# Converting the turned attention probabilities on other engines, in an attention and MLP kernel

**Profiler page.** How to read it: one execution, slowest core, us unless ns; L and a number is a source line. 1 busy time by engine, 2 the same in 40 slices (tenths; PEclk the granted TensorE clock), 3 DMA queues, 4 the chain that set the end, 5 groups by cost and what they waited for, 6 DMA issues and landing times.

```text
span 1558.4 us, 25672 instructions
## 1 busy us (share of the span) xinstructions
PE 1526.5 (98%) x8368; PEld 1328.7 (85%) x8368; DVE 1317.3 (85%) x2820; ACT 1130.2 (73%) x2516; POOL 962.2 (62%) x1208
## 2 busy tenths in 40 slices
PE   7999999999999999999999999999999999999997
PEld 6878888888888888888888888888888877888885
DVE  6888888888888888888888888888888878788888
ACT  5777787777777877787777777777777875555553
POOL 2667666766676667666766676667566754454444
PEclk9999999999999999999999999999999999999999
DMA  8455555556554645464546554655566541111100
GB/s 288 86 87 89 85 119 89 89 89 119 96 98 88 118 88 89 89 116 88 89 89 121 90 103 82 122 89 88 99 119 128 103 126 41 42 41 51 45 15 27
DMA packets 458629, 144.81 MB, mean 93 GB/s; under 512 B 435456, under 2 KB 449792, under 8 KB 458496
## 3 DMA queue, kind: packets, MB, share of 16 engines
q1 hardware_dynamic: 458496, 143.18, 47.7%
HBM read 25.70 MB, written 8.39 MB: 22 GB/s over the span
## 4 chain that ended last, share of the span: by engine, by line
PE 49%; DVE 23%; ACT 15%; issue 7%; DMA 3%; POOL 1%; SPq 0%; DVEq 0%; ACTq 0%
PE ring L791 24%; PE ring L865 8%; PE ring L1442 7%; ACT probs L512 6%; PE out_ps L879 5%; DVE probs L700 5%; DVE pT_lo L687 4%; PE out_ps L1466 3%; ACT half_hi L476 3%; DVE kT_lo L673 3%; ACT kT_hi L458 2%; ACT zT_hi L458 2%; DVE v_lo L673 2%; DVE probs L706 1%; DMA turned_hi<-half_hi 1%
## 5 line engine op out<-in xcount | busy, mean ns | idle before, releaser
L421 POOL TENSOR_TENSOR half_lo<-probs,half_hi 128x512 f16<-128x512 f32 (+3 forms) x512 | 507.7, 1022 | 18.4 <-DMA turned_lo<-half_lo 15.7
L415 POOL TENSOR_SCALAR probs<-probs,row_inv 128x512 f32<-128x512 f32 (+3 forms) x512 | 265.0, 537 | 405.7 <-DVE row_inv L709 405.7
L512 ACT ACTIVATE probs<-probs,neg_max 128x512 f32<-128x512 f32 (+3 forms) x512 | 284.6, 556 | 271.4 <-DVE neg_max L706 270.7
L706 DVE CUSTOM_DVE_ANT_0 probs<-probs,key_rel 128x512 f32<-128x512 f32 (+3 forms) x512 | 264.8, 536 | 56.6 <-DVE probs L700 2.0
L700 DVE TENSOR_SCALAR probs<-ring 128x512 f32<-128x512 f32 (+1 forms) x384 | 227.4, 592 | 2.9 <-POOL half_lo L421 2.3
L476 ACT CAST half_hi<-probs 128x512 f16<-128x512 f32 (+3 forms) x512 | 207.8, 458 | 3.5 <-DMA turned_hi<-half_hi 2.8
L482 ACT ACTIVATE pT_hi<-turned_hi 128x1664 fp32r<-128x1664 f16 x128 | 204.4, 1597 | 0.0
L1070 POOL TENSOR_TENSOR kept_lo<-hid,kept_hi 128x512 fp32r<-128x512 f32 x62 | 103.4, 1694 | 141.8 <-ACT kept_hi L1134 141.8
L687 DVE TENSOR_SCALAR pT_lo<-turned_lo 128x1664 fp32r<-128x1664 f16 x128 | 177.3, 1385 | 1.2 <-DMA turned_lo<-half_lo 1.0
L791 PE MATMUL ring<-kT_hi,qT_hi 128*128 128x512 f32 (+3 forms) x512 | 168.7, 330 | 5.6 <-DVE kT_lo L673 5.5
L791 PE MATMUL ring<-kT_lo,qT_hi 128*128 128x512 f32 (+3 forms) x512 | 166.1, 324 | 0.0
(11 more groups left out here) (167 smaller groups left out, 4055.6 us busy)
## 6 DMA issues: line engine op xcount, KB each, us to landing
xin<-x SPq DMA_DIRECT2D x8, 512.0 KB, 4.8
attn_T<-out_T SPq DMA_DIRECT2D x7, 512.0 KB, 3.9
x<-x SPq DMA_DIRECT2D x7, 512.0 KB, 4.0
attn_in<-attn_T SPq DMA_DIRECT2D x7, 512.0 KB, 4.9
out<-y_out SPq DMA_DIRECT2D x7, 512.0 KB, 3.0
wq_raw<-wqT SPq DMA_DIRECT2D x4, 512.0 KB, 9.8
wk_raw<-wkT SPq DMA_DIRECT2D x4, 512.0 KB, 10.4
wv_raw<-wvT SPq DMA_DIRECT2D x4, 512.0 KB, 10.9
```

The costliest lines, as they stand in the source:

```text
L415: pool.tensor_scalar(blk, blk, row_inv[:, n:n + 1], PROB_SCALE, ALU.mult, ALU.mult).then_inc(probs_ready, 1)
L421: pool.tensor_tensor(half[1][:, cols], probs[:, AREA[i]:AREA[i] + WIDTH[i]], half[0][:, cols], ALU.subtract).then_inc(half_lo_ready, 1)
L512: act.activation(blk, blk, ACT.Exp, bias=neg_max[:, i:i + 1], scale=-1.0, accum_out=row_sum[:, n:n + 1]).then_inc(exp_done, 1)
L706: dve.tensor_tensor_reduce(blk, blk, key_rel[:, S - WIDTH[i]:S], -SLOPE[h], 3e38, ALU.add, ALU.min, neg_max[:, i:i + 1]).then_inc(max_read ...
```

**Starting point.**

| what | before |
|---|---|
| time, median of 3 | 1559.78 us |
| profiled execution: time, span | 1560.33 us, 1558.4 us |
| busy share: TensorE, VectorE, ScalarE, GpSimd | 98%, 85%, 73%, 62% |
| TensorE busy from 300 to 600 us | 299.68 of 300 us |
| VectorE, ScalarE, GpSimd busy from 300 to 600 us | 258.25, 233.45, 200.36 us |
| chain that ended last, by engine | PE 49%, DVE 23%, ACT 15%, issue 7%, DMA 3%, POOL 1% |
| of it, line pT_lo on DVE | 4% |
| pT_hi on ACT, pT_lo on DVE, 128 each | mean 1597 ns, 1385 ns |

**Computes.**

```python
# x: (8, 512, 256); 16 heads of 128; Wq, Wk, Wv: (2048, 256); Wo: (256, 2048)
h = layernorm(x) * (1 + ca) + sa                 # ca, sa, ga, ...: from c @ wmod, per batch
q, k, v = h @ Wq.T, h @ Wk.T, h @ Wv.T           # split into 16 heads
scores = clip(q @ k.T / sqrt(128), -1024, 1024) + alibi_and_causal_mask
z = softmax(scores) @ v
x = x + ga * (z @ Wo)
h = layernorm(x) * (1 + cb) + sb
g = silu(h @ w_gate) * (h @ w_up)                # keep the 2 largest magnitudes of every 4
x = x + gb * (keep_2_of_4(g) @ w_down)
```

**Modification.** pT_hi goes from ScalarE to GpSimd, at the start of its slot, with a wait for the attention product that last read pT_hi. pT_lo goes from VectorE to ScalarE, where pT_hi was. VectorE converts neither. The rows of x are loaded as four DMAs with a semaphore each, in the slots 2 to 5 of a batch; the attention output is stored as two DMAs in the slots 6 and 7 (both in slot 2, and the rows in slots 2 and 3, for the last batch). The remainders of the weight chunks are computed in two halves with v's remainder between them.

```diff
@@ -87,6 +87,15 @@
 
 GATE_UP_FROM = HEADS - 8
 GATE_UP_HI_IN_SLOT = {HEADS - 6: 0, HEADS - 4: 1, HEADS - 3: 2}
+
+
+
+STORE_FROM = 6
+
+
+def stored_through(batches):
+
+    return 16 + 16 * KT * batches
 
 
 def slot_uses(g):
...
@@ -341,23 +351,35 @@
             turn(1, turned_lo_landed)
 
         def store_attention(b, src):
-            sp.wait_ge(out_taken, KT * (b + 2))
-            sp.dma_start(attn_T[b].rearrange("(k p) n -> p k n", p=P), src[:, :, :]).then_inc(out_T_free, 16)
-
-        def load_x(b):
+            for k in range(KT):
+                store_half(b, src, k)
+
+        def store_half(b, src, k):
+            sp.wait_ge(out_taken, KT * (b + 1) + k + 1)
+            sp.dma_start(attn_T[b, k * P:(k + 1) * P, :], src[:, k, :]).then_inc(out_T_free, 16)
+
+        def load_x(b, tiles):
 
             sp.wait_ge(hT_ready, KT * b)
-            sp.dma_start(xin[:, :, :], x[b % B].rearrange("(t p) d -> p t d", p=P)).then_inc(x_loaded, 16)
+            for t in tiles:
+                sp.dma_start(xin[:, t, :], x[b % B, t * P:(t + 1) * P, :]).then_inc(x_tile_loaded[t], 16)
 
         for g in range(HEADS):
             b, h = divmod(g, H)
-            if h == BEHIND:
-                if b > 0:
-                    store_attention(b - 1, out_T)
-                load_x(b + 1)
-                if b == LAST:
-                    sp.wait_ge(out_T_free, 16 * B)
-                    sp.dma_start(h_full[:, :, :], attn_T[0].rearrange("(k p) n -> p k n", p=P)).then_inc(attn_loaded, 16)
+
+
+            if b < LAST:
+                if BEHIND <= h < BEHIND + TT:
+                    load_x(b + 1, [h - BEHIND])
+                if b > 0 and STORE_FROM <= h < STORE_FROM + KT:
+                    store_half(b - 1, out_T, h - STORE_FROM)
+            elif h == BEHIND:
+                store_attention(b - 1, out_T)
+                load_x(b + 1, [0, 1])
+            elif h == BEHIND + 1:
+                load_x(b + 1, [2, 3])
+                sp.wait_ge(out_T_free, stored_through(LAST))
+                sp.dma_start(h_full[:, :, :], attn_T[0].rearrange("(k p) n -> p k n", p=P)).then_inc(attn_loaded, 16)
             if GATE_UP_FROM <= g < GATE_UP_FROM + 4:
 
                 n = g - GATE_UP_FROM
@@ -406,8 +428,18 @@
                 pool.tensor_scalar(dst[:, t, :], xin[:, t, :], rstd[:, t:t + 1], shift[:, t:t + 1],
                                    ALU.mult, ALU.add).then_inc(x_normed, 1)
 
+        def pT_hi(heads):
+
+            if heads >= BEHIND:
+                pool.wait_ge(ring_filled, USE["z", heads - BEHIND] + 1)
+            pool.wait_ge(turned_hi_landed, 16 * heads)
+            pool.tensor_scalar(pT[0][:, :, :], turned[0][:, :, :], 1.0 / PROB_SCALE, 1.0,
+                               ALU.mult, ALU.mult).then_inc(pT_hi_ready, 1)
+
         def slot(g):
             b, h = divmod(g, H)
+            if g > 0:
+                pT_hi(g)
             for n, i in enumerate(BLOCK_ORDER):
                 if n in (0, 3):
                     wait_alone(pool, inv_ready, g * 2 + (1 if n == 0 else 2))
@@ -441,6 +473,7 @@
         layernorm_scale(1)
         for g in range(HEADS):
             slot(g)
+        pT_hi(HEADS)
         gate_up_lo(3)
 
 
@@ -476,11 +509,11 @@
             act.copy(half[0][:, HALF_AT[i]:HALF_AT[i] + WIDTH[i]],
                      probs[:, AREA[i]:AREA[i] + WIDTH[i]]).then_inc(half_hi_ready, 1)
 
-        def pT_hi(heads):
-
-            act.wait_ge(turned_hi_landed, 16 * heads)
-            act.activation(pT[0][:, :, :], turned[0][:, :, :], ACT.Copy,
-                           scale=1.0 / PROB_SCALE).then_inc(pT_hi_ready, 1)
+        def pT_lo(heads):
+
+            act.wait_ge(turned_lo_landed, 16 * heads)
+            act.activation(pT[1][:, :, :], turned[1][:, :, :], ACT.Copy,
+                           scale=1.0 / PROB_SCALE).then_inc(pT_lo_ready, 1)
 
         def pick_gates(b):
             act.wait_ge(out_taken, KT * (b + 1))
@@ -488,7 +521,7 @@
 
         def take_out(b, dst):
             act.wait_ge(out_summed, b + 1)
-            act.wait_ge(out_T_free, 16 * b + 16)
+            act.wait_ge(out_T_free, stored_through(b))
             act.wait_ge(gate_picked, b + 1)
             for k in range(KT):
                 act.activation(dst[:, k, :], out_ps[k][:, :], ACT.Copy, scale=gate_now[:, k:k + 1]).then_inc(out_taken, 1)
@@ -516,7 +549,7 @@
             if ahead:
                 hi(("q", g + 1), qT[0][:, :], slope_scale(g + 1))
             if not ahead:
-                pT_hi(g)
+                pT_lo(g)
             half_hi(g, 0)
             if ahead:
                 hi(("k", g + 1), kT[0][:, :])
@@ -572,15 +605,17 @@
         dve.wait_ge(c_steps, 2)
         dve.tensor_tensor(c_silu[:, :, :], c_sb[:, :, :], c_exp[:, :, :], ALU.mult).then_inc(c_ready, 1)
 
-        def weight_lo(n):
+        def weight_lo(n, halves=range(2)):
             dve.wait_ge(weights_hi, n + 1)
-            dve.tensor_tensor(weight_chunk(n, 1), chunk_of(raw, n), weight_chunk(n, 0).bitcast(F32),
-                              ALU.subtract).then_inc(weights_lo, 1)
+            dst, whole, first = weight_chunk(n, 1), chunk_of(raw, n), weight_chunk(n, 0).bitcast(F32)
+            size = dst.shape[1] // 2
+            for a in halves:
+                part = slice(a * size, (a + 1) * size)
+                dve.tensor_tensor(dst[:, part, :], whole[:, part, :], first[:, part, :], ALU.subtract).then_inc(weights_lo, 1)
 
         def statistics(count, tiles=range(TT), src=xin):
-            if tiles[0] == 0:
-                dve.wait_ge(x_loaded, 16 * count)
             for t in tiles:
+                dve.wait_ge(x_tile_loaded[t], 16 * (count - 1))
                 dve.bn_stats(bn[:, t, :], src[:, t, :]).then_inc(stats_steps, 1)
 
         def mean_and_variance(count):
...
@@ -681,11 +717,6 @@
             dve.wait_ge(hT_hi, KT * (count - 1) + k + 1)
             dve.tensor_tensor(hT[1][:, k, :], h_full[:, k, :], hT[0][:, k, :].bitcast(F32),
                               ALU.subtract).then_inc(hT_ready, 1)
-
-        def pT_lo(heads):
-            dve.wait_ge(turned_lo_landed, 16 * heads)
-            dve.tensor_scalar(pT[1][:, :, :], turned[1][:, :, :], 1.0 / PROB_SCALE, None,
-                              ALU.mult).then_inc(pT_lo_ready, 1)
 
         def slot(g):
             b, h = divmod(g, H)
@@ -713,15 +744,16 @@
             dve.reciprocal(row_inv[:, 3:4], row_sum[:, 3:4]).then_inc(inv_ready, 1)
             if h == H - 2:
 
-                dve.wait_ge(out_T_free, 16 * b + 16)
+                dve.wait_ge(out_T_free, stored_through(b))
                 modulate("ln", b + 1, b + 2)
             if ahead:
                 lo(("q", g + 1), [t[:, :] for t in qT], slope_scale(g + 1))
                 lo(("k", g + 1), [t[:, :] for t in kT])
-            if g > 0:
-                pT_lo(g)
             if g == FIRST_TURN:
                 first_residual()
+            if g > 0:
+                for n in LO_IN_SLOT.get(g, ()):
+                    weight_lo(n, [0])
             if ahead:
                 lo(("v", g + 1), [v_part(s, g + 1) for s in range(2)])
             if h == H - 2:
@@ -729,7 +761,7 @@
             if g == 1:
                 take_second_mods()
             for n in LO_IN_SLOT.get(g, ()):
-                weight_lo(n)
+                weight_lo(n, [1] if g > 0 else range(2))
             if GATE_STEPS_FROM <= g < GATE_STEPS_FROM + len(GATE_STEPS):
                 gate_step(g - GATE_STEPS_FROM)
             if h == 5 and b == LAST:
...
@@ -783,7 +815,7 @@
         def await_weight(w, g):
 
             if g < H and g % 4 == 0:
-                pe.wait_ge(weights_lo, CHUNK[w, g // 4] + 1)
+                pe.wait_ge(weights_lo, 2 * CHUNK[w, g // 4] + 2)
 
         def accumulate(out, terms):
 
@@ -1040,7 +1072,7 @@
         store_attention(LAST, heads.out_T_last)
         for b in range(3, B):
             if b == LAST:
-                sp.wait_ge(out_T_free, 16 * (B + 1))
+                sp.wait_ge(out_T_free, stored_through(B))
             load(b)
             store(b - 3)
         for b in range(B - 3, B - 1):
@@ -1151,7 +1183,7 @@
             unit(0, 0, 0)
             unit(0, 0, 1)
             silu_of(0, 0, 2)
-            tail.pT_hi(HEADS)
+            tail.pT_lo(HEADS)
             magnitude(0, 0, 2)
             silu_of(0, 0, 3)
             down_weight_hi(0)
@@ -1337,7 +1369,6 @@
             hidden(0, 0, 2, reused=False)
             residual(1, 0)
             statistics(1)
-            tail.pT_lo(HEADS)
             hidden(0, 0, 3, reused=False)
             hidden(0, 1, 0, reused=False)
             tail.z_lo(HEADS - 1)
```

More of the change, by code:

```diff
@@ L240, in attention_phase @@
     x_loaded = sem("x_loaded")
+    x_tile_loaded = [sem(f"x_tile_loaded{t}") for t in range(TT)]
     stats_steps = sem("stats_steps")
@@ L561, in scalar_heads @@
         tail = Names()
-        tail.z_hi, tail.pT_hi, tail.take_out = z_hi, pT_hi, lambda: take_out(LAST, out_T_last)
```

(6 more changed lines are left out.)

**Effect.** The kernel now needs 0.69% more time.

The changed kernel takes 1571.09 us (median of 4 runs, 1569.95 to 1572.36) against 1560.65 us of the kernel before, run on the same chip: a ratio of 1.0069, 95% interval 1.0051 to 1.0086. It is 10.4 us slower. Its profiled execution has a span of 1570.5 us, that of before 1558.4.

The account below looks back on a forecast made before the run. It took TensorE, almost never idle in the attention stage, to lose 0.2 to 0.4 us per head in hidden gaps. About 0.16 us per head over 128 heads, 20 us, plus 2, gave 1538 us, range 1518 to 1560.

Parts of the forecast that it names:

- the sum: Whole kernel: about 0.16 us gained per head over 128 heads, 20 us, plus 2, giving 1538 us.
- TensorE loses 0.2 to 0.4 us per head to hidden gaps: Attention stage: gaps before the attention product (0.27 us instead of 0.12) and the scores lose 0.2 to 0.4 us per head.
- VectorE is relieved by 1.35 us per head and this is worth some 20 us: VectorE loses pT_lo, 1.35 to 1.68 us per head, and can start the next softmax up to 0.7 us earlier.
- GpSimd's conversion costs 1.6 us, and it gets 0.6 back: GpSimd: pT_hi's 1664 columns cost 1.6 us; its 384-column subtraction, 1600 ns beside VectorE's pT_lo, gets about 0.6 us back.
- The conversion still ends about when the row sums arrive, so it costs nothing: GpSimd, idle 3.2 us per head before scaling: pT_hi waits for the preceding attention product, yet ends about when row sums arrive.
- Pieces and halves are worth 1 or 2 us: Row loads in pieces and weights in halves: claimed worth 1 or 2 us in all.
- The way in which it would be slower: GpSimd reads f16 at half rate, pT_hi takes 2.8 us, scores wait 0.25 us per head: 1590 us; chance of slower 0.13.

**Why the prediction was wrong.**

The prediction was 1538 us, faster; measured were 1571.1 us against 1560.65, slower. The main cause of the loss is that GpSimd, which works in order, now waits ahead of each head's scaling for the transpose of the preceding head's first plane. With that wait alone taken away the kernel took 1559.8 us, as before (ratio 1.0001); that is 11 us for the wait. This still leaves it 22 us above the forecast. The larger part of these is that GpSimd's conversion holds up VectorE's softmax instructions, a cost that the sum didn't have. Without the wait and with only 256 of 1664 columns converted the kernel took 1542.3 us, 17.5 less.

A slot is the work of one head, from the first score matmul to the next head's. Plain slots are the 91 of batches 1 to 7 without the first and the last two of a batch.

**TensorE loses 0.2 to 0.4 us per head to hidden gaps.** Wrong in size. I read it from one slot, which took 9.7 us. Of the 91 plain slots of the kernel before, 70 were within 0.08 us of 9.37, which no kernel here went below, and the mean was 9.44. Gaps that seem to be idle time, such as 0.17 us for a matmul of 256 columns behind one of 128, are in the slots at the floor as well.

**VectorE is relieved by 1.35 us per head and this is worth some 20 us.** The relief was real, but it isn't worth that much in each head. With GpSimd neither waiting for the landing nor converting more than 256 of 1664 columns the kernel took 1542.3 us, 16.3 less than before; it leaves out most of a plane's conversion altogether, so a kernel that has to make the whole conversion somewhere need not reach this. The gain lies in batch 0 (slot 17 starts at 189.4 instead of 196.8 us), where before the chain of waits ran through VectorE and not through TensorE, and at the borders of batches. Only 4.9 us of it lie in the plain slots, 0.05 us each where the sum had 0.16. That the total comes near the forecast gain is luck.

**GpSimd's conversion costs 1.6 us, and it gets 0.6 back.** Right: 1611 ns on average, and the 384-column remainder went from 1600 to 958 ns.

**The conversion still ends about when the row sums arrive, so it costs nothing.** This is the step that failed, in two ways. First, I took the landing of turned_hi as given. It was: 3.6 us into the slot, with the conversion at 4.0. But one in five landed late, with packets of the instruction queues in between: 1.4 us late in the changed kernel, 1.1 in the kernel before. Before, ScalarE's conversion came 3.7 us behind the usual landing and hid this; the change left 0.4 us. Of the 10 us that the plain slots lost, most stand in the late slots and the ones behind them: beyond 9.37 us each, these hold 12.1 us in all, against 2.5 in the kernel before and 0.9 with the wait taken away. Making the landings later still, by a wait for the second plane too, took the kernel to 1758.5 us. Secondly, the row sums themselves were moved. While GpSimd converts, VectorE's softmax instruction is held up: in the timeline of the changed kernel in batch 0 the 384-column one takes 1.68 us,

```profile
...
101.69 1.58 POOL L436 TENSOR_SCALAR pT_hi<-turned_hi 128x1664 fp32r<-128x1664 f16 x1 [1.29 <-PE ring L897]
...
102.00 1.68 DVE L737 CUSTOM_DVE_ANT_0 probs<-probs,key_rel 128x384 f32<-128x384 f32 x1
...
```

and in the kernel before, at the same place, 0.56:

```profile
...
100.60 0.56 DVE L706 CUSTOM_DVE_ANT_0 probs<-probs,key_rel 128x384 f32<-128x384 f32 x1
...
```

The long one ends at 103.68, 0.41 us behind the conversion's end at 103.27, so most of it is waiting. In all, VectorE gave back 81 of the 177 us that it had saved. In plain slots without a late landing the reciprocal of the row sums ends 5.96 us into the slot as a rule, which is later than before the change (5.77, the median); in those with one, in which the conversion had not yet begun, 5.14. The Trainium skill, "SBUF — State Buffer", section "Who interferes with whom", says that a VectorE instruction with two SBUF inputs contends with a GpSimd instruction that reads SBUF, and that the one that comes second is blocked until the first is done. The trace agrees: this instruction has two, and it waited out the conversion; VectorE's remainders of q, k and v, with one input in PSUM, weren't held up: with the conversion moved behind the scaling, 120 of the 128 for k began while GpSimd converted, and took 691 ns as everywhere. The same section has tensor_scalar, VectorE's operation for pT_lo, among those that can contend with GpSimd. That agrees with GpSimd's 384-column remainder: 1600 ns before, 958 after, and 1613 with both conversions put back. I had priced the lock only in the direction in which it was to go away.

Doing the whole conversion instead of 256 columns took the kernel from 1542.3 to 1559.8 us, 17.5 us. No run divides this between the blocked VectorE and GpSimd's own 1.2 us, but the trace without the landing wait points at VectorE. GpSimd was through with the whole conversion and idle until the row sums came in 127 of 128 heads:

```profile
...
L452 POOL TENSOR_SCALAR probs<-probs,row_inv 128x512 f32<-128x512 f32 x128 | 88.7, 693 | 109.7 <-DVE row_inv L745 109.7
...
```

So its own length didn't hold the scaling; the row sums did, which came 5.96 us into a plain slot there and 5.14 with 256 columns.

From the kernel before to the changed one the steps are 1558.6 - 16.3 + 17.5 + 11.3 = 1571.1 us. This adds up by construction, as each step is the difference of two measured kernels; and the kernel before itself took 1558.6 to 1560.65 us in the groups of runs that these come from.

**Pieces and halves are worth 1 or 2 us.** Not shown in the changed kernel: with the conversions moved and nothing else changed it took 1572.0 us (ratio 1.0083 against 1.0069, the intervals overlap). With the old conversions they cost 10 us (1569.7), where the sum had a gain of 1 or 2. The remainders in halves took VectorE 30.9 instead of 21.0 us, in the batch in which it sets the time; that this is the cause, and not the loads and stores in pieces, is argued.

**The way in which it would be slower.** I named GpSimd reading f16 at half rate, a late scaling and late scores, 1590 us in all. The path was right (scaling, half_hi, kT_hi, kT_lo, scores); its trigger was not the rate, as the conversion took 1.6 us, but the landing.

**What to carry to other kernels.**

Before an instruction is moved ahead of another on an in-order engine, list what it waits for and compare its slack with the worst arrivals in the trace, not the median: late transposes cost nothing that shows while the conversion came 3.7 us behind their usual landing, and 11 us at 0.4. When work goes from VectorE to GpSimd, look which instructions it will lie beside in its new place, in both directions. Read the floor of a repeated stage from many of its turns: here one slow slot suggested a gain in each head, and most turns had none.

**What the runs showed of the hardware that was not expected.**

- A DMA transpose of 1664 columns of f16 landed 3.8 to 4.0 us after its issue, but 5.4 us where packets of the instruction queues began in between (26 of 26 late landings in the changed kernel; 5 of 102 others had such packets too). Such packets aren't enough: in the kernel with the conversion behind the scaling, 35 transposes of the first plane had them and landed within 4.2 us, and only 2 of 128 were late. That the packets delay a transpose is inferred from the coincidence; what decides when they do is open.

The landings of turned_hi in the changed kernel, and what ended GpSimd's idle time before the conversion (us, times):

```profile
...
  PE ring L897: 160.5, 94
  DMA turned_hi<-half_hi: 54.9, 23
...
DMA to landing us min/median/max: 3.8/4.0/5.7
```

- VectorE's 256-column instruction with two SBUF inputs, 426 ns, took 1204 ns on average where GpSimd's conversion ran beside it in 108 of 128 heads (1348 ns in these), and 427 ns again where this was shortened to 256 columns.
- The 16 chunks of weights' remainders took VectorE 21.0 us in whole pieces of 1024 columns. In 32 halves they took 30.9 us with the old conversions, 31.9 with GpSimd's conversion behind its scaling, and 26.6 in the changed kernel. So the cost of a cut isn't fixed; that it depends on what GpSimd does beside it is a guess.
